# Five expert slots per two scan steps in place of four, with the tile order and the gate schedule moved to match

### Which function is being tuned?

```
x = x + layernorm(ssm(layernorm(x)))        # x: (8, 512, 128)
x = x + layernorm(experts(layernorm(x)))

ssm:      rmsnorm; project to step sizes, B and C (state 64);
          per chunk of 64 tokens, from a zero state:
              h = exp(dt*A)*h + dt*B*x ;  y = sum_n h*C
          (y + x*D) @ out_proj.T
experts:  softmax gate over 8 experts, top 2 kept as weights cw;
          h = gelu(x @ W1[e] + b1[e])  (128 -> 512), y = h @ W2[e] + b2[e]
          out = sum_e cw[e] * y[e]      # all 8 experts are computed for every token
```

### What does the change do?

Slots beside the scan come at 10 per four steps (2 and 3 in turn) in place of 8. In the second half of the tokens, three groups in place of four are scanned over all four chunks together, so that tile 2 has all its groups after step 53 in place of 55. The iterations at which tiles 1 to 3 are attended, normalised and gated come sooner. The unit from which the wider ring of `up` banks is used and the expert from which a second bank takes the `down` sums are now worked out from the slot table: unit 72 in place of 64, and expert 18 (the second of tile 2) in place of 17.

```diff
-TOGETHER = (7, 4)
+TOGETHER = (7, 3)
...
-LATE_UNITS = HTILES * UNITS
...
         def experts_bank(j, e):
-            return drive[0] if j >= HTILES and e % 2 else y_bank
+            late = j * EXPERTS + e - LATE_EXPERT
+            return drive[0] if late > 0 and late % 2 else y_bank
...
                 if k == 0:
-                    wait_for(pe, expert_added, j * EXPERTS + e - (1 if j > HTILES or j == HTILES and e > 0 else 0))
-                    if j == HTILES and e == 1:
+                    expert = j * EXPERTS + e
+                    wait_for(pe, expert_added, expert - (1 if expert > LATE_EXPERT else 0))
+                    if expert == LATE_EXPERT + 1:
                         pe.wait_ge(scanned, STEPS)
...
-ATTEND_AT = (31, 41, 57, 67)
+ATTEND_AT = (31, 41, 54, 66)
 ATTEND_FIRST = 1
-STATS_AT = (32, 43, 59, 70)
-POOL_ATTN_AT = (30, 41, 58, 68)
-MID_AT = (33, 44, 61, 72)
-POOL_MID_AT = (32, 43, 60, 71)
-ENTER_AT = (34, 45, 63, 74)
-Z2_AT = (34, 46, 64, 77)
-GATE_AT = (35, 49, 65, 79)
-LOGITS_AT = (37, 50, 65, 78)
-POOL_GATE_AT = (35, 50, 67, 83)
-WEIGHTS_AT = (39, 55, 67, 81)
-COMBINE_AT = (40, 56, 69, 84)
-BIAS_AT = (40, 56, 73, 89)
-
-FOLD_AT = 66
+STATS_AT = (32, 43, 56, 69)
+POOL_ATTN_AT = (30, 41, 54, 67)
+MID_AT = (33, 44, 57, 71)
+POOL_MID_AT = (32, 43, 56, 70)
+ENTER_AT = (34, 45, 58, 73)
+Z2_AT = (34, 46, 59, 75)
+GATE_AT = (35, 47, 60, 76)
+LOGITS_AT = (37, 48, 61, 76)
+POOL_GATE_AT = (35, 47, 60, 77)
+WEIGHTS_AT = (39, 51, 63, 79)
+COMBINE_AT = (40, 52, 64, 80)
+BIAS_AT = (40, 52, 65, 82)
+
+FOLD_AT = 65
...
-SLOTS_BESIDE, SLOTS_ALONE = 8, 2
+SLOTS_BESIDE, SLOTS_ALONE = 10, 2
...
+LATE_UNITS = -(-first_slot(STEPS + 1) // H_RING_LATE) * H_RING_LATE
+LATE_EXPERT = next(q for q, s in enumerate(LAST_SLOTS) if s >= first_slot(STEPS + 1))
```

### Where does the old version spend its time?

How to read it: one execution, slowest core, us unless ns; L and a number is a source line. 1 busy time by engine, 2 the same in 40 slices (tenths; PEclk the granted TensorE clock), 3 DMA queues, 4 the chain that set the end, 5 groups by cost and what they waited for, 6 DMA issues and landing times.

```text
span 200.8 us, 3255 instructions; the slowest of 8 cores (198.6 to 200.8 us)
## 1 busy us (share of the span) xinstructions
PE 162.9 (81%) x1014; PEld 115.1 (57%) x1014; DVE 159.9 (80%) x315; ACT 108.2 (54%) x271; POOL 96.3 (48%) x91
## 2 busy tenths in 40 slices
PE   4779496627799767929999798799996899999990
PEld 1435252202355223716768566677864799999990
DVE  5483989999999999499999999959999775343223
ACT  6279968799569993306432243023232256667650
POOL 8800007767877777240956566662565733031001
PEclk9999855555555555575699999559999699999999
DMA  4101110057200079100000000000000000000000
GB/s 79 34 20 20 11 18 23 26 162 283 20 0 26 28 190 230 41 16 0 3 0 0 0 5 0 2 0 3 13 0 0 0 3 0 16 3 0 13 3 13
DMA packets 11641, 6.55 MB, mean 33 GB/s; under 512 B 4440, under 2 KB 10216, under 8 KB 11624
## 3 DMA queue, kind: packets, MB, share of 16 engines
q1 hardware_dynamic: 11624, 6.34, 12.7%
HBM read 4.96 MB, written 0.46 MB: 27 GB/s over the span
## 4 chain that ended last, share of the span: by engine, by line
PE 35%; DVE 30%; issue 11%; ACT 1%; DVEq 0%; POOLq 0%; POOL 0%
DVE state L1093 16%; PE h_bank L892 8%; PE y_bank L905 7%; DVE term L1109 7%; PE c_rows L831 5%; PE drive L813 4%; PE misc L854 3%; PE drive L905 2%; PE drive L892 1%; DVE attn_shift L1131 1%; PE c_rows L892 1%; DVE ffn_acc L1173 1%; DVE z_tok L1187 1%; PE misc L872 1%; PE h_bank L784 1%
## 5 line engine op out<-in xcount | busy, mean ns | idle before, releaser
L533 POOL TENSOR_TENSOR y_acc<-y_acc,term 128x512 f32<-128x512 f32 x56 | 71.0, 1270 | 32.7 <-DVE term L1109 32.5
L1093 DVE TENSOR_TENSOR_SCAN state<-decay,drive 128x512 f32<-128x512 f32 x64 | 77.7, 1213 | 5.5 <-PE drive L813 4.5
L674 ACT ACTIVATE hidden<-h_bank,late 128x128 f32<-128x128 f32 x96 | 30.7, 364 | 50.9 <-PE h_bank L892 50.4
L813 PE MATMUL drive<-b_spread,u_rows 128*128 128x128 bf16 x256 | 34.2, 278 | 17.7 <-DVE state L1093 14.9
L636 ACT ACTIVATE decay<-delta,a_neg 128x252 f32<-128x252 f32 (+1 forms) x88 | 45.5, 601 | 5.1 <-DVE state L1093 4.8
L813 PEld LDWEIGHTS drive<-b_spread,u_rows 128*128 128x128 bf16 x256 | 23.4, 124 | 32.8 <-DVE state L1093 22.0
L1109 DVE TENSOR_TENSOR term<-state,c_rows 128x512 f32<-128x512 f32 x56 | 37.2, 664 | 0.0
L892 PE MATMUL h_bank<-z2T,w_up 128*128 128x128 f32 x192 | 35.3, 311 | 0.1
L831 PE MATMUL c_rows<-c_sb,chunk_rows 12*128 12x512 bf16 (+1 forms) x64 | 33.2, 518 | 2.2 <-DVE term L1109 2.1
L905 PE MATMUL y_bank<-w_down,hidden 128*128 128x128 f32 x192 | 28.6, 297 | 4.2 <-DVE ffn_acc L1173 3.4
L892 PEld LDWEIGHTS h_bank<-z2T,w_up 128*128 128x128 f32 x192 | 28.2, 211 | 6.5 <-ACT hidden L674 3.3
(11 more groups left out here) (156 smaller groups left out, 177.4 us busy)
## 6 DMA issues: line engine op xcount, KB each, us to landing
w_up<-in_W SPq DMA_DIRECT2D x1, 2048.0 KB
w_down<-in_W SPq DMA_DIRECT2D x8, 256.0 KB
b_spread<-b_rep SPq DMA_DIRECT2D x48, 16.0 KB
x_in<-in_x SPq DMA_DIRECT2D x2, 128.0 KB, 3.0
b_spread<-b_rep SPq DMA_DIRECT2D x16, 8.0 KB
out<-z_tok SPq DMA_DIRECT2D x4, 64.0 KB, 1.6
c_parts_dram<-cb_part SPq DMA_DIRECT2D x2, 96.0 KB, 5.7
c_sb<-c_parts_dram SPq DMA_DIRECT2D x6, 32.0 KB
```

The source lines that it names most:

```text
L533: nc.gpsimd.tensor_tensor(sums, sums, term[:, a % TERM_RING, :, :], ALU.add).then_inc(term_added, 1)
L674: nc.scalar.activation(hidden[:, unit % HIDDEN_RING, :], up_bank(unit)[:, 0:P], ACT.Gelu, bias=b_up[:, e, k:k + 1]).then_inc(hidden_ready, 1)
L813: last = nc.tensor.matmul(to[:, n, :, :, :], u_rows[:, h * HBLOCKS + q, :], b_spread[k][:, :, q, first:first + GROUP, :], start=True, stop ...
L1093: nc.vector.tensor_tensor_scan(state[:, i % STATE_RING, :], decay[:, decay_slot(h, g), w, :, :].rearrange("p n t -> p (n t)"), drive[i % 2 ...
```

### How fast was the old version?

| | before |
|---|---|
| median of 3 runs | 203.49 us (203.22 to 203.53) |
| profiled execution, time | 202.75 us |
| its span on the slowest core | 200.8 us |
| TensorE busy (matmuls) | 162.9 us, 81% |
| VectorE busy | 159.9 us, 80% |
| ScalarE busy | 108.2 us, 54% |
| GpSimd busy | 96.3 us, 48% |
| mean granted TensorE clock, cores 0 to 7 | 0.786 to 0.804 |

### What was predicted before the run?

The prediction took VectorE to bound the scan at full clock and TensorE to set the pace behind it. Its sum was 203.5 - 6.2 + 3.1 + 1.3 = 201.7 us, range 198.0 to 205.3 us.

### Faster or slower?

The kernel now needs 5.9% more time.

The changed kernel takes 215.47 us (median of 4 runs, 214.88 to 216.10) against 203.48 us before: a ratio of 1.059, 95% interval 1.055 to 1.064. It is 12 us slower, outside the range of the prediction and on the other side of it.

What follows compares the result with a forecast made beforehand.

Steps and rivals of the forecast that it cites:

- 14 units leave the tail, 6.2 us: In the tail behind the scan: 14 units move into the slack beside the scan, for 6.2 us less tail.
- Five units fit beside two steps at full clock: Beside the scan, two steps with five units: 3.3 us of TensorE against at least 3.4 us of VectorE.
- Six neighbouring pairs cost 0.5 us each, 3.1 us in all: Beside the scan, 6 of 16 experts' downs wait for an add: 0.5 us new VectorE idle each, 3.1 us in all.
- its way to a slower kernel: Waits beside the scan idle TensorE; clock falls to 0.50 once or twice more, giving 205 us; chance of slower 0.27.
- Heavier slots at half clock, 1.3 us: First half-clock stretch of the scan: TensorE already full, half a unit more per step costs about 1.3 us over three steps.
- The tighter gate chain just fits: Gates of tiles 2 and 3: the tighter chain was taken to just fit, with no time in the sum.

### Why was the prediction wrong?

The main cause: with five units per two steps, six of 16 experts beside the scan have their down products in the iteration right after the last expert's. All their sums go to one bank, and VectorE still added the last one two iterations after its products. TensorE stood waiting for that add, and then VectorE for the `drive` bank that TensorE writes ahead of each scan. With those six adds one iteration sooner and nothing else different, the changed kernel took 204.7 us in place of 215.5 us; with six adds one iteration later and nothing else, the kernel before took 216.1 us in place of 203.0 us.

Point by point:

- **14 units leave the tail, 6.2 us.** Right as a mechanism and near in size. The tail got 5.0 us shorter with the change, and 7.1 us shorter once the waits were gone (42.9 to 35.8 us). The difference is only in part half clock: the three cores with 6.8 us of it in the tail took 39.8 us, but the four with at most 0.5 us of it still took 37.2 us.
- **Five units fit beside two steps at full clock.** Right for TensorE. With about that load padded onto the changed kernel with four slots, the scan's steps 43 to 63 took 49.0 us, as before. What was put at nothing is VectorE's share: with the waits gone it is busy 49.8 us in these steps, on a core at full clock, against 47.2 us before, for three more adds (0.8 us) and tile 2's gate work that now comes within the scan.
- **Six neighbouring pairs cost 0.5 us each, 3.1 us in all.** This is the step that failed. The pairs and the order of the waits were right (five of the six gaps lie ahead of a scan), but the price was 10.8 us, as the run with the sooner adds shows, or 1.8 us each. Two things were missing. At full clock a gap was 0.94 us and not 0.5, because the prediction set 0.89 + 0.22 us of TensorE against 0.59 us of product and left out the hand-overs: 0.14 us from add to downs, and 0.42 us from the start of drive to the start of the scan where it had 0.22. On the one core of the changed kernel whose clock stayed up, steps 43 to 63 took 55.7 us against 52.0 us with the sooner adds: 3.7 us for the four gaps that lie there. About as much again came with the clock, which the sum held fixed: around these waits TensorE idles (on the slowest core busy 2.48 us of 4, with the clock at half in the next 4 us), and the median core took 59.9 us for the same steps, 4.2 us more. At half clock such a gap measured 2.03 us in the kernel before with later adds. The prediction named this as its way to a slower kernel, gave slower a chance of about a quarter and priced it at 205 us, as one or two more stretches. With the change the median core had 12 us of these steps at half clock, against 5 us before and 2 us with the sooner adds. The half clock alone is not the loss either: with four slots put back it lasted 13.7 us on the median core, and the steps took 50.5 us. Without these waits it cost little; with them it about doubled their price.
- **Heavier slots at half clock, 1.3 us.** The mechanism was right, and this term was too small as well. Steps 39 to 43 took 4.6 us longer with the change. With the waits gone it was still 3.8 us, and with four slots for the first six steps 0.4 us. The 2.9 us in which VectorE waited for tile 0's bias lie in the same stage and were missed. With the bias moved ahead the kernel was 1.0 us faster, within the noise, and VectorE waited for TensorE's downs there instead; the run with four slots for the first six steps removes both, so their shares are not shown apart.
- **The tighter gate chain just fits.** Not quite. With four slots put back the kernel still took 207.1 us against 203.2 us for the kernel before beside it. The median core lost about 1 us in its stages, but a few cores lost more at a low clock, and the slowest core is the time.

So even without the waits the change did not pay. With the sooner adds the tail is 7.1 us shorter, but steps 39 to 43 and 43 to 63 are 3.8 us longer each, and the kernel took 204.7 us against 203.2 us. Only with the lighter start as well did it come to 201.5 us against 203.0 us, a gain of 0.7%.

The terms of the sum were each a local delay at a fixed clock. The Trainium skill, "TensorE: Matmul & The Clock Gate", section "What's actually happening", says that a monitor sets the clock by how busy TensorE has recently been; the trace of the slowest core agrees: 2.48 us busy of 4 at 124 us, then 0.50. On core 0 the same 2.48 us had no fall behind it, so the fall is not certain from one such stretch. By the Trainium skill, "PSUM — Partial Sum Buffer", section "PSUM bank collisions raise a hardware error", two engines may not touch one bank of the same partitions at once even in different columns, so that two halves of the one bank would not have removed the wait; no run here shows it, and it wasn't tried on the chip.

What stays open: how the 3.9 us that the kernel loses with four slots put back divide between the gates, the tile order and the limits worked out from the slot table; and why the tail is 1.4 us longer with the waits than without where the clock is up. Of the 3.8 us by which the middle of the scan stays longer with the sooner adds, VectorE's own work makes 2.6 us.

### What carries over to other kernels?

When a slot table is made denser, look at the gaps between consecutive users of a single buffer, and not at the mean rate: 2.5 slots per step turned an even spacing of two iterations into ones and twos, while the release stayed at two. A lag written for the old spacing has to be derived from the new one, as the bank and ring limits were here. And where an engine's clock follows its activity, price a wait of that engine at both clocks, and count a wait in which it idles as a possible loss of the higher one.

### What did the runs show of the hardware?

More matrix work made a kernel faster: with 28 extra up products the changed kernel with four slots put back went from 207.1 to 205.7 us. On cores 4 to 7 the granted clock stayed at 1.00 in every 4 us window from 108 to 160 us, except for one stretch on core 4 (0.60 and 0.97 in the two windows from 148 us). Without the extra products these four cores spent 3 to 24 us between step 43 and step 63 at half clock. With its idle time filled TensorE mostly kept its clock here, and the 6.2 us of added products did not lengthen the scan.

The same idle time does not always bring a fall. In one execution of the changed kernel, TensorE was busy for 2.48 us of the window from 124 to 128 us on two cores; one was at 0.50 in the next window and the other at 1.00.

When the clock rises again is not a property of the kernel alone. In one execution of the changed kernel with four slots put back, identical cores took between 7.7 and 12.7 us for steps 39 to 43. On eight cores the slowest sets the time, so that a fall that hits one core in eight is paid in full.
